# Gated delta rule layer: diagonal blocks stored straight from the key products and scaled by beta after their load, with decay products ahead of the key sums

### Which function is being tuned?

```python
# layer 1, per head (6 heads, keys of 128, values of 32), over 1024 tokens
q, k, v = [silu(causal_conv4(xn @ W)) for W in (Wq, Wk, Wv)]
beta = sigmoid(xn @ Wb)
g    = -exp(A_log) * softplus(xn @ Wa + dt_bias)
q, k = l2norm(q) * 128 ** -0.5, l2norm(k)
def step(S, (q_t, k_t, v_t, g_t, b_t)):
    S = S * exp(g_t)
    u = (v_t - k_t @ S) * b_t
    S = S + outer(k_t, u)
    return S, q_t @ S
x = x + (rmsnorm(o) * norm_w * silu(xn @ Wg)) @ Wo
# then 6 pairs of local attention (window 32, 16 heads of 64) and gated ffn, on layernorm(x)
```

### Which lines change?

The diagonal blocks of `at` are stored to DRAM straight from the tile by four DMAs for each group of three heads (one for each block row), not copied, turned or scaled first. The substitution reads the loaded blocks with rows and columns exchanged. The factor beta is turned by TensorE and ScalarE, goes to DRAM and back to the same 48 partitions, and VectorE multiplies the loaded halves by it before the substitution. The sums of squared keys move from inside the loop of projections to behind the first decay products and to other PSUM banks; decay and key products of the fourth head are pulled forward; the transposes of the values stand behind the first key products, and the scaling of the values ahead of the substitution. Two filler products are dropped, and GpSimd makes three decay inputs before it squares the keys.

```diff
                     if attend:
                         by_block = "g (k i) n -> (g k) (i n)"
-                        scratch_a, scratch_t = [[ap[hs[0] * NB:(hs[-1] + 1) * NB] for hs in groups] for ap in scratch]
-                        for g, heads in enumerate(groups):
-                            for h in heads:
-                                sp.wait_ge(lb_ready, h + 1)
-                                at_h = slice(h % HG * NB, (h % HG + 1) * NB)
-                                sp.dma_start(scratch_a[g][at_h].rearrange("g p n -> p g n"), lb[:, h, :, :])\
-                                    .then_inc(lb_stored[g], 16)
-                            sp.wait_ge(lb_stored[g], 16 * HG)
+                        scratch_a, scratch_t = [[ap[hs[0] * NB:(hs[-1] + 1) * NB] for hs in groups] for ap in scratch[0:2]]
+                        def store_blocks(g):
+
+                            heads = slice(groups[g][0], groups[g][-1] + 1)
+                            sp.wait_ge(a_ready, heads.stop)
+                            for k in range(NBL):
+                                r = at_block(k)
+                                sp.dma_start(scratch_a[g][:, r, :].rearrange("g p n -> p g n"),
+                                             at[r, heads, :, k * BL:(k + 1) * BL].rearrange("p h b n -> p (h b) n"))\
+                                    .then_inc(a_stored[g], 16)
+
+                        def load_blocks(g):
+
+                            sp.wait_ge(a_stored[g], 16 * NBL)
                             sp.dma_start(whole_of(sub_a[g]), scratch_a[g].rearrange(by_block, k=NBL))\
                                 .then_inc(a_loaded[g], 16)
+
+                        store_blocks(0)
+                        sp.wait_ge(beta_taken, 1)
+                        sp.dma_start(scratch[2], beta_turned[:]).then_inc(beta_stored, 16)
+                        load_blocks(0)
+                        sp.wait_ge(beta_stored, 16)
+                        for g in range(len(groups)):
+                            at_g = slice(g * HG * NB, (g + 1) * HG * NB)
+                            sp.dma_start(sub_beta[g][:], scratch[2][at_g].rearrange("g (k i) -> (g k) i", k=NBL))\
+                                .then_inc(beta_loaded, 16)
+                        store_blocks(1)
+                        load_blocks(1)
                         for g, heads in enumerate(groups):
                             sp.wait_ge(solved, g + 1)
...
                     def key_sums():
 
-                        pe.wait_ge(gates_taken, 2)
+                        pe.wait_ge(conv_ready, NCH)
                         for h in range(H1):
                             again, group = divmod(h, SUM_GROUPS)
                             pe.wait_ge(k_sq_ready, h + 1)
-                            ins = pe.matmul(p[5][at_block(group), :], pick[:, 1 - again:1 - again + BL],
+                            ins = pe.matmul(p[0][at_block(group), :], pick[:, 1 - again:1 - again + BL],
                                             k_sq[:, h, :, :].rearrange("p b n -> p (b n)"),
                                             start=(again == 0), stop=(again == 1), skip_group_check=True)
...
                         pe.wait_ge(sum_rows_taken, 1)
                         for b in range(NB):
-                            ins = pe.transpose(p[5][:, b * P:b * P + m], lsq[0:m, b * P:(b + 1) * P], ident[0:m, 0:m])
+                            ins = pe.transpose(p[1][:, b * P:b * P + m], lsq[0:m, b * P:(b + 1) * P], ident[0:m, 0:m])
...
-                        if n == SUMS_AT:
-                            key_sums()
-                    if behind:
-                        warm(C)
...
-                    turn_sums()
-                    if behind:
-                        warm(C)
                     pe.wait_ge(g_ready, 1)
+                    pe.wait_ge(gates_taken, 2)
                     g = t24[:, 0, :, :].rearrange("p b h -> p (b h)")
                     for i, m in enumerate((le, gt, ones)):
                         ins = pe.matmul(p[4][:, i * NB * H1:(i + 1) * NB * H1], m, g,
                                         start=True, stop=True)
                     ins.then_inc(cum_ready, 1)
-                    for h in range(HG):
-                        if h < 2:
-                            pe.wait_ge(conv_ready, NCH - 3 + h)
-                        else:
-                            pe.wait_ge(cum_exp, 1)
-                        decay(h)
+                    pe.wait_ge(conv_ready, NCH - 3)
+                    decay(0)
+                    key_sums()
+                    decay(1)
+                    pe.wait_ge(cum_exp, 1)
+                    decay(2)
                     pe.wait_ge(silu_ready, CQ)
+                    key_products(0)
+                    decay(3)
+                    for h in range(1, HG):
+                        key_products(h)
 
                     if behind:
                         pe.wait_ge(s_ready, NB)
...
@@ -856,19 +871,20 @@
                         ins = pe.transpose(at_b[:, P:VD], act_qkv[0:VD - P, CV + 1, b * P:(b + 1) * P],
                                             ident[0:VD - P, 0:VD - P])
                     ins.then_inc(v_turned, 1)
-                    for h in range(HG):
-                        key_products(h)
-
+                    turn_sums()
+                    key_products(3)
                     pe.wait_ge(v_ready, 2)
-                    pe.wait_ge(conv_ready, NCH)
-                    pe.wait_ge(rk_ready, 2)
-                    for h in range(HG, H1):
+                    for h in range(HG + 1, H1):
                         decay(h)
-                    for h in range(HG, H1):
+                    pe.wait_ge(beta2_ready, 1)
+                    pe.transpose(p[0][0:H1 * NB, 0:P], beta_heads[:, :, :].rearrange("p h b -> p (h b)"), ident)\
+                        .then_inc(beta_up, 1)
+                    for h in range(HG + 1, H1):
                         key_products(h)
 
                     pe.wait_ge(g_spread, 1)
                     pe.wait_ge(cum_exp, 1)
+                    pe.wait_ge(beta_taken, 1)
...
-                        if n == NCH:
-                            m = SUM_GROUPS * BL
-                            a.wait_ge(sum_rows_ready, 1)
-                            a.activation(lsq[0:m, :], p[5][0:m, :], ACT.Copy).then_inc(sum_rows_taken, 1)
...
-                    def take_blocks(h):
-                        a.wait_ge(a_ready, h + 1)
-
-                        if h >= HG:
-                            a.wait_ge(lb_ready, h - HG + 1)
-                        for k in range(NBL):
-                            r = at_block(k)
-                            last = a.activation(atc[r, h % HG, :, :], at[r, h, :, k * BL:(k + 1) * BL], ACT.Copy)
-                        last.then_inc(atc_ready, 1)
...
                         a.wait_ge(o_done, len(gave_output))
                     a.activation(ex[:].rearrange("p i b h -> p (i b h)"), p[4][:, 0:3 * NB * H1], ACT.Exp)\
                         .then_inc(cum_exp, 1)
-                    a.wait_ge(k_ss_ready, 1)
-                    link(a.activation(t24[:, 3, :, :].rearrange("p b (i g) -> p b i g", i=2),
-                                      blocks(p[5])[:, :, 0:SUM_GROUPS * BL].rearrange("p b (g n) -> p b n g", n=BL)
-                                      [:, :, 0:2, :], ACT.Ln, bias=c(C_L2)))
-                    for i, scale in ((4, -1.0), (5, -0.5)):
-                        a.activation(t24[:, i, :, :], t24[:, 3, :, :], ACT.Exp, scale=scale).then_inc(rk_ready, 1)
                     for h in range(HG):
                         decays(h)
+                    m = SUM_GROUPS * BL
+                    a.wait_ge(sum_rows_ready, 1)
+                    a.activation(lsq[0:m, :], p[0][0:m, :], ACT.Copy).then_inc(sum_rows_taken, 1)
+                    decays(HG)
                     a.wait_ge(v_turned, 1)
                     for i in range(2):
                         a.activation(vt[:, 2 * i:2 * i + 2, :],
                                      p[6 + i][:, 0:2 * VD].rearrange("p (b n) -> p b n", b=2), ACT.Copy)\
                             .then_inc(v_ready, 1)
-                    for h in range(HG):
-                        take_blocks(h)
-                    for h in range(HG, H1):
+                    a.wait_ge(k_ss_ready, 1)
+                    link(a.activation(t24[:, 3, :, :].rearrange("p b (i g) -> p b i g", i=2),
+                                      blocks(p[1])[:, :, 0:SUM_GROUPS * BL].rearrange("p b (g n) -> p b n g", n=BL)
+                                      [:, :, 0:2, :], ACT.Ln, bias=c(C_L2)))
+                    for i, scale in ((4, -1.0), (5, -0.5)):
+                        a.activation(t24[:, i, :, :], t24[:, 3, :, :], ACT.Exp, scale=scale).then_inc(rk_ready, 1)
+                    for h in range(HG + 1, H1):
                         decays(h)
-                    for h in range(HG, H1):
-                        take_blocks(h)
```

(70 more changed lines are left out.)

### Where does the old version spend its time?

The page is one execution under the profiler, slowest core; times in us unless marked ns, Lnnn a source line. Parts: engine busy times, 40 slices in busy tenths (PEclk is TensorE's granted clock), DMA queues, the critical chain, the costliest instruction groups (busy, mean ns, idle before and its releaser), DMA issues. The chain is left out here.

```text
span 839.6 us, 23802 instructions; the slowest of 8 cores (835.1 to 839.6 us)
## 1 busy us (share of the span) xinstructions
PE 775.2 (92%) x8921; PEld 562.3 (67%) x8921; DVE 652.2 (78%) x1370; ACT 562.0 (67%) x1165; POOL 472.0 (56%) x538
## 2 busy tenths in 40 slices
PE   7777898886899789999999999999999999999986
PEld 3365865656776356777777777777777777777765
DVE  4867649568734688898888988988988889889862
ACT  4574545574422457877788877788777888777864
POOL 2822317613421697667767767677667776676610
PEclk9997599887599999999999999999999999999997
DMA  3012000012013512452227222622252222222220
GB/s 102 2 38 39 3 2 1 1 37 41 2 52 118 168 40 74 110 147 59 59 65 192 63 64 58 197 65 57 65 182 71 66 59 65 64 58 63 66 53 16
DMA packets 57330, 56.39 MB, mean 67 GB/s; under 512 B 22912, under 2 KB 55552, under 8 KB 56448
## 3 DMA queue, kind: packets, MB, share of 16 engines
q1 hardware_dynamic: 57216, 54.86, 25.2%
HBM read 21.10 MB, written 1.90 MB: 27 GB/s over the span
## 5 line engine op out<-in xcount | busy, mean ns | idle before, releaser
L2040 POOL TENSOR_TENSOR turn<-turn,rs 128x512 f32<-128x512 f32 x120 | 122.7, 1043 | 102.3 <-ACT rs L1937 102.3
L2031 POOL TENSOR_TENSOR turn<-prod 128x512 f32<-128x512 f32 x120 | 153.4, 1279 | 0.0
L2100 DVE TENSOR_TENSOR prod<-banks,tt_tabs 128x1024 f32<-128x1024 f32 x120 | 145.4, 1213 | 4.3 <-PE banks L1751 3.4
L1751 PE MATMUL banks<-w2s,y 128*128 128x512 f32 x240 | 122.9, 593 | 0.0
L2060 POOL TENSOR_TENSOR sqh<-sq 128x256 f32<-128x256 f32 x120 | 87.1, 728 | 57.5 <-ACT sq L1913 56.5
L1913 ACT ACTIVATE sq<-banks 128x512 f32<-128x512 f32 x120 | 70.6, 588 | 11.5 <-DVE prod L2100 6.5
L1769 PE MATMUL banks<-msk,turn 128*128 128x128 f32 x480 | 73.9, 277 | 3.2 <-DVE at_kx L2130 1.6
L1809 PEld LDWEIGHTS banks<-pre_v,pt 128*32 128x32 f32 x1920 | 49.8, 108 | 27.4 <-ACT ot L1968 21.2
L1809 PE MATMUL banks<-pre_v,pt 128*32 128x130 f32 x1920 | 66.1, 277 | 0.0
L1788 PE MATMUL banks<-at_kx,qt 128*32 128x128 f32 x1920 | 64.9, 276 | 0.0
L1769 PEld LDWEIGHTS banks<-msk,turn 128*128 128x128 f32 x480 | 54.6, 141 | 13.4 <-issue 10.0
(11 more groups left out here) (263 smaller groups left out, 1792.6 us busy)
## 6 DMA issues: line engine op xcount, KB each, us to landing
pre_v<-v_tok SPq DMA_DIRECT2D x360, 65.0 KB, 2.1
w2s<-in_weights SPq DMA_DIRECT2D x4, 2713.5 KB, 12.5
pre_v<-v_tok SPq DMA_DIRECT2D x236, 32.5 KB, 1.9
act_room<-in_weights SPq DMA_DIRECT2D x1, 2713.5 KB, 13.0
act_room<-in_weights SPq DMA_DIRECT2D x1, 2048.0 KB, 9.2
w1s<-in_w SPq DMA_DIRECT2D x1, 966.0 KB, 7.4
lower<-pre_v SPq DMA_DIRECT2D x12, 64.0 KB, 1.8
sub_a<-lower SPq DMA_DIRECT2D x4, 192.0 KB, 3.0
```

Source lines behind the costliest of these rows:

```text
L1751: pe.matmul(a_bank(n), shifted(y, t), w[t // MT % WSLOTS][:, at:at + 512], start=True, stop=True).then_inc(proj_done, 1)
L2031: gp.tensor_tensor(turn[:, r % ROTS, :, :].rearrange(halves, s=2), prod[:, r % 2, 0, :, :].rearrange(halves, s=2), prod[:, r % 2, 1, :, :] ...
L2040: gp.tensor_tensor(turn[:, r % ROTS, :, :], turn[:, r % ROTS, :, :], along(rs[:, s % 2, kind, :], DH), ALU.mult).then_inc(rot_done, 1)
L2100: v.tensor_tensor(prod[:, r % 2, :, :, :], a_bank(n).rearrange("p (h d) -> p h d", h=HU).unsqueeze(1) .to_broadcast([P, 2, HU, DH]), tabs[ ...
```

### What were the times without the change?

| | |
|---|---|
| time, median of 3 runs | 841.68 us (841.4 to 842.01) |
| the profiled execution | 841.38 us, span of its slowest core 839.6 us |
| spans of the 8 cores | 835.1 to 839.6 us |
| granted TensorE clock, mean per core | 0.944 to 0.952 |
| busy: TensorE, VectorE, ScalarE, GpSimd | 92%, 78%, 67%, 56% |
| first stage: last convolution to first substitution | about 41 to 58.6 us |
| second stage: the same | about 158.5 to 178.6 us |

### What was expected?

No engine is full in the delta layer's stages; a chain from last convolution through key products to substitution sets the end. Gains of 2.7 and 3.1 us, together 5.8, less 0.4 for stalls, gave 836.3 us, range 832.8 to 839.5.

### What happened to the run time?

The kernel needs nearly the same time, 0.38% less.

The changed kernel takes 837.68 us (median of its runs) beside 840.9 us of the kernel before: ratio 0.9962, 95% interval 0.9951 to 0.9973. Timed once more, in another session, it took 837.80 beside 841.2 us, ratio 0.9966 (0.9953 to 0.9978). It is about 3.2 us faster, inside the predicted range and short of the forecast 5.4 us. Every ratio here leaves out the executions in which the cores of one die ran at a lower clock and took over 1% longer.

The account below looks back on a forecast made before the run.

Parts of the forecast that it names:

- The wait behind the key sums goes: First stage of the delta layer: VectorE's last convolutions no longer wait 1.86 us behind the key sums (1.92 us of products).
- The first weighing comes 4.2 us earlier in the first stage and 4.1 in the second: Delta layer, VectorE's first key weighing: at about 42.8 us instead of 47.04, and at about 162.3 instead of 166.42.
- Beta is the last to arrive, 12.9 us from weighing to substitution: Both stages: norms, store, load and scaling of beta make 12.9 us, giving back 1.3 and 0.8 us.
- The 4 us more that the prediction feared for this trip: Beta's round trip, queued on SyncE, takes 4 us more than traced per stage, ending at 844 us; chance of slower 0.07.
- The second group's scaling costs 0.69 us: Before the substitution in each stage: scaling the second group's loaded blocks by beta adds 0.69 us.
- The values' scaling leaves the joins and half of it counts: Joins, VectorE: the values' scaling of about 0.9 us leaves, and half may count, 0.5 us per stage.
- stage 1 was forecast to win 2.7 us: First stage of the delta layer: 4.2 - 1.3 - 0.7 + 0.5 = 2.7 us won.
- stage 2 was forecast to win 3.1: Second stage of the delta layer: 4.1 - 0.8 - 0.7 + 0.5 = 3.1 us won.

### Why was the prediction right in sign and range, and too large in size?

The change made the kernel 3.2 us faster (837.68 beside 840.9 us); the forecast was 5.4 us. The main cause of the gain is that the sums of squared keys left the loop of projections: with that call alone moved, the kernel before took 836.14 beside 841.2 us, by the ratio of 0.9943 4.8 us less. The other parts of the change gave part of it back: the changed kernel on the same chip took 837.80 us. The moved call works in two ways. VectorE's last convolutions no longer wait behind the sums, 1.7 to 1.8 us in each stage. And with that call alone moved TensorE stood idle for 0.44 instead of 1.99 us in the second stage and stayed at full clock there, where the kernel before fell to half: the key products of three heads took 2.94 instead of 5.19 us.

- **The wait behind the key sums goes.** Right for the first stage, where 1.86 us were forecast and the convolutions ended 1.9 us earlier. They ended 1.8 us earlier in the second stage too, where the forecast named only the new order. With the call alone moved, the first stage kept almost nothing (the next step grew from 5.9 to 7.7 us) and the second kept all and more, by the clock. The prediction had the cause and no term for what it does to the clock.
- **The first weighing comes 4.2 us earlier in the first stage and 4.1 in the second.** This is the term that was sized wrong first. It was 2.9 and, from the stage's opening, 3.6 us. One head of decays or key products takes 1.0 us on TensorE (2.05 us for two, 1.06 for one), and the trace of before had it: 24 decay products, three heads, in 3.04 us. The forecast put 3.6 us between the last convolution (41.1 - 1.9) and the first weighing (42.8), and the row of sums, two decays and one head of key products took 4.9.
- **Beta is the last to arrive, 12.9 us from weighing to substitution.** The mechanism and the sum were right: 13.1 and 12.7 us, and VectorE waited 0.9 to 2.2 us for beta's load. The parts of the sum missed in both directions, so that its closeness is in part luck. On core 0, first stage, the store of beta began 8.3 us after the first weighing; the load began 1.3 us after the store, and both halves of beta had landed 2.5 us later. The Trainium skill, "DMA: Bandwidth & Descriptors", "Anatomy of one DMA — SWDGE (gpsimd) path", gives about 2.0 us as the fixed cost of a DMA that GpSimd issues. SyncE issued these; each of beta's loads took 1.8 to 3.0 us, mostly near 2.0, and the store was shorter. The 4 us more that the prediction feared for this trip did not come.
- **The second group's scaling costs 0.69 us.** Right: 0.68 us, and the substitution of both groups grew by 0.8 us in the first stage and 1.1 in the second.
- **The values' scaling leaves the joins and half of it counts.** Wrong: nothing counted. The two traces show it, core 3, second stage, before and changed, VectorE around the place it left:

```profile
220.81 0.92 DVE L1566 TENSOR_TENSOR vb<-vt,t 128x768 f32<-128x768 f32 x1
221.65 0.28 DVE L1312 TENSOR_TENSOR x<-banks,xt 128x128 f32<-128x128 f32 x1
222.10 0.43 DVE L1557 TENSOR_TENSOR pre_v<-banks,t 64x256 f32<-64x256 f32 x1 [0.18 <-PE banks L787]
```

```profile
217.30 0.29 DVE L1315 TENSOR_TENSOR x<-banks,xt 128x128 f32<-128x128 f32 x1
218.41 0.43 DVE L1567 TENSOR_TENSOR pre_v<-banks,t 64x256 f32<-64x256 f32 x1 [0.82 <-PE banks L802]
```

  The last line comes 19.6 us after the last substitution before the change and after it: the wait for TensorE grew from 0.18 to 0.82 us instead.
- **What the forecast had no term for: TensorE's clock.** With the fillers dropped, TensorE stood idle 2.9 us ahead of the key sums of the second stage, and on five of eight cores the next products ran partly at half clock (6.3 to 7.7 us to the first weighing, beside 4.9). With three fillers put there, all cores took 4.9 us and the kernel 836.96 us. A second place, core 3, in the last joins before the local layers, before and changed:

```profile
231.03 4.30 PE L796 MATMUL banks<-tt_tabs,kb 128*128 128x128 f32 x24
```

```profile
227.34 5.49 PE L811 MATMUL banks<-tt_tabs,kb 128*128 128x128 f32 x24
```

  The next 24 products of that line take 2.94 us at full clock in both. On this core 1.2 us of the gain were lost here, at an instruction that no one edited. In the mean of the cores this stretch of joins took 0.6 us longer than before, in the second timing 0.1.

Step by step, stage 1 was forecast to win 2.7 us and won 0.5; stage 2 was forecast to win 3.1 and won 1.4. The second timing of the changed kernel showed 0.5 and 2.0 by the same steps. With the new order and the old way of the blocks the kernel timed at 0.9993 of the kernel before, with the old order and the new way of the blocks at 0.9994, so neither the direct stores nor the order explains the gain by itself on the slowest core; in the mean of the cores they brought 1.7 and 0.8 us. The order alone fell short of the single moved call, which it contains, for two reasons that its trace shows: it dropped the fillers and lost clock on six cores, and it made the key norms late, on which the old way of the blocks waits. From the first weighing to the substitution it took 14.3 and 14.0 us in the two stages, the single moved call 11.6 in both. The new way of the blocks needs the norms only for beta, and this is where it helps the order: 13.1 and 12.7 us.

### What carries over to other kernels?

A product that stands in TensorE's queue ahead of one that another engine waits for is paid by that engine; moving one such call was worth 4.3 us in the mean of the cores, and rebuilding the path of the blocks alone 0.8. Price a reordered chain by the length of the row on the engine that ends it, from rows of the same instruction, and ask in which stage that chain, and not another, ends last. Where a stage runs on both of TensorE's clock levels, an edit that removes filler work or moves the stage's start can give the gain back at places that nobody touched, so look at the granted clock of every core, not at one core's timeline.

### What did the runs show of the hardware?

- The same idle time of 2.92 us ahead of the same products was followed by full clock on some cores and by half clock on others (1.92 and 3.63 us); with fillers in it, by full clock on all eight. In the kernel before 1.99 us of idle time were followed by half clock on all eight cores; with the sums alone moved the idle time there was 0.44 us and the clock full on all eight.
- With an identical program the spans of the cores lay up to 6.8 us apart (830.0 to 836.8 us in the changed kernel). When the local layers begin, after the stretches where the clock changes, the cores lie 5.5 us apart (273.6 to 279.1); the local layers themselves took 511.1 to 512.3 us.
- The time of the slowest of eight cores can hide a gain: with the new order and the old way of the blocks the mean span fell by 1.7 us and the time by 0.6 us (ratio 0.9993).
